# An expert's up half ahead of the convolution, its two limits apart, and one product moved from GpSimd to VectorE

### What is the reference?

```python
# Mamba: u = silu(conv4(u)); dt = softplus(...); B, C from u
h = exp(dt[:, :, None] * A) * h + (dt * u)[:, :, None] * B[:, None, :]   # state by state
y = einsum('bdn,bn->bd', h, C)
y = (y + u * D) * silu(z)
# expert (dense over 512 tokens, weight 0 where a token doesn't route to it)
gate = minimum(x[..., ::2], 7.0)
up   = clip(x[..., 1::2], -7.0, 7.0)
inter = (up + 1.0) * gate * sigmoid(1.702 * gate)
out  += (inter @ down + down_bias) * weight
```

### What was edited?

Three things move. TensorE makes the up half in slot 1 ahead of the convolution, instead of in slot 2 behind it. ScalarE puts one decay between the two limits of the up half: the lower limit stays at r = 0, the upper one is a function of its own at r = 1. The product of silu and routing weight (`weight_gate`) leaves GpSimd, where it stood in slot 0 of the next chunk, and is done by VectorE in slot 3 of the same chunk, behind the third scan (r = 2); what it waits for is the same.

```diff
@@ tensor, loop over k and s
-                    if s == 2 and k > K0:
-                        loop_up(k - K0 - 1)
                     if s == 3 and k + 2 < NCH:
                         dt_step(k + 2)
                     b_step(m + 2)
...
                         mean_part(k)
+                    if s == 1 and k > K0:
+                        loop_up(k - K0 - 1)
                     if s == 1 and k + 2 < NCH:
                         u_step(k + 2)
@@ scalar
                 act.wait_ge(s_lup, n + 1)
                 nc.scalar.activation(WD_[:, 0, :], WD_[:, 0, :], ACT.Relu, bias=BUL[:, e, m:m + 1]).then_inc(s_lu1, 1)
+
+            def limit_up_above(n):
                 act.wait_ge(s_lu1, n + 1)
                 nc.scalar.activation(WD_[:, 0, :], WD_[:, 0, :], ACT.Relu, scale=-1.0, bias=C14[:]).then_inc(s_lu2, 1)
...
                         if k > K0 and s == 2 and r == 0:
                             limit_up(k - K0 - 1)
+                        if k > K0 and s == 2 and r == 1:
+                            limit_up_above(k - K0 - 1)
...
             limit_up(2 * NLOOP - 1)
+            limit_up_above(2 * NLOOP - 1)
@@ vector
+            def weight_gate(n):
+                dve.wait_ge(s_lsg, n + 1)
+                dve.wait_ge(s_wl, 16 * (n // 2 + 1))
+                if n:
+                    dve.wait_ge(s_lin, n)
+                nc.vector.tensor_tensor(SGW[:], SGL, WR[:], ALU.mult).then_inc(s_lsw, 1)
...
+                        if k >= K0 and s == 3 and r == 2:
+                            weight_gate(k - K0)
@@ gpsimd
-            def weight_gate(n):
-                pool.wait_ge(s_lsg, n + 1)
-                pool.wait_ge(s_wl, 16 * (n // 2 + 1))
-                if n:
-                    pool.wait_ge(s_lin, n)
-                nc.gpsimd.tensor_tensor(SGW[:], SGL, WR[:], ALU.mult).then_inc(s_lsw, 1)
...
-                if s == 0 and k > K0:
-                    weight_gate(k - K0 - 1)
-            weight_gate(2 * NLOOP - 1)
```

### Where does the old version spend its time?

The page is one execution under the profiler, slowest core; times in us unless marked ns, Lnnn a source line. Parts: engine busy times, 40 slices in busy tenths (PEclk is TensorE's granted clock), DMA queues, the critical chain, the costliest instruction groups (busy, mean ns, idle before and its releaser), DMA issues.

```text
span 645.9 us, 6291 instructions
## 1 busy us (share of the span) xinstructions
PE 474.2 (73%) x1572; PEld 179.9 (28%) x1572; DVE 559.0 (87%) x629; ACT 427.3 (66%) x719; POOL 506.8 (78%) x160
## 2 busy tenths in 40 slices
PE   4646695868686668686888686878687878669596
PEld 3413141423232323131323132323232323123142
DVE  3539999999999999989897989798989997998653
ACT  3645958677686476777767786678667866784520
POOL 0027988989898679899979798979897989799900
PEclk9866778868787798798888888879787988888699
DMA  5198291928274619193828293728372937291011
GB/s 199 53 235 209 64 215 32 217 68 175 79 151 114 124 40 199 57 181 89 199 78 178 72 215 94 161 73 215 89 166 68 219 94 162 69 219 48 9 50 42
DMA packets 36492, 81.04 MB, mean 125 GB/s; under 512 B 5024, under 2 KB 6960, under 8 KB 34152
## 3 DMA queue, kind: packets, MB, share of 16 engines
q1 hardware_dynamic: 36312, 80.28, 52.1%
q10 hardware_dynamic: 144, 0.36, 0.2%
HBM read 68.22 MB, written 12.40 MB: 125 GB/s over the span
## 4 chain that ended last, share of the span: by engine, by line
DVE 34%; PE 25%; issue 20%; ACT 15%; POOL 3%; DMA 2%; SPq 1%; DVEq 0%; ACTq 0%; POOLq 0%
DVE HS L1018 19%; DVE DB L1000 6%; PE WPU L468 5%; ACT DA L749 4%; PE BQ L507 4%; PE YP L531 3%; PE YP L525 3%; PE WPD L433 3%; ACT L868 3%; ACT L862 3%; DVE WPD L986 2%; DVE LG L977 2%; DVE WPD L984 2%; POOL PR L1190 2%; DMA DTREP<-scr_dt 1%
## 5 line engine op out<-in xcount | busy, mean ns | idle before, releaser
L1190 POOL TENSOR_TENSOR PR<-HS,CREP 128x2048 f32<-128x2048 f32 x72 | 326.2, 4531 | 64.5 <-DVE HS L1018 64.5
L1018 DVE TENSOR_TENSOR_SCAN HS<-DA,CARRY,DB 128x512 f32<-128x512 f32 (+1 forms) x256 | 302.6, 1205 | 23.0 <-ACT DA L749 22.4
L749 ACT ACTIVATE DA<-DTREP,AN 128x512 f32<-128x512 f32 x288 | 196.6, 686 | 109.7 <-DVE HS L1018 104.1
L1200 POOL TENSOR_TENSOR DB<-DUREP,BS 128x1024 f32<-128x1024 f32 x72 | 170.3, 2365 | 42.1 <-DMA DUREP<-scr_du 36.9
L507 PE MATMUL BQ<-U,WB 128*128 128x512 f32 x144 | 107.9, 841 | 72.1 <-DVE DB L1000 68.6
L531 PE MATMUL YP<-PR,PB 128*32 128x512 f32 x576 | 102.6, 732 | 20.3 <-POOL PR L1190 19.8
L1000 DVE TENSOR_TENSOR DB<-DUREP,BQ 128x1024 f32<-128x1024 f32 x72 | 86.1, 1196 | 7.5 <-DMA DUREP<-scr_du 7.1
L1018 DVE TENSOR_TENSOR_SCAN HS<-DA,HINIT,DB 128x512 f32<-128x512 f32 (+1 forms) x64 | 62.9, 998 | 8.3 <-ACT DA L749 8.2
L507 PEld LDWEIGHTS BQ<-U,WB 128*128 128x128 f32 x144 | 29.5, 235 | 119.1 <-DVE DB L1000 101.5
L493 PE MATMUL WPD<-U,WDT 128*128 128x512 f32 x36 | 22.8, 718 | 36.9 <-issue 34.7
L468 PE MATMUL WPU<-XN,WU 128*128 128x256 f32 (+1 forms) x190 | 41.7, 367 | 2.6 <-DVE XN L908 2.6
(11 more groups left out here) (155 smaller groups left out, 555.9 us busy)
## 6 DMA issues: line engine op xcount, KB each, us to landing
DUREP<-scr_du SPq DMA_DIRECT2D x72, 256.0 KB, 4.5
DTREP<-scr_dt SPq DMA_DIRECT2D x72, 256.0 KB, 7.7
CREP<-scr_c SPq DMA_DIRECT2D x72, 256.0 KB, 10.5
scr_du<-DU SPq DMA_DIRECT2D x18, 256.0 KB, 2.0
scr_dt<-DTS SPq DMA_DIRECT2D x18, 256.0 KB, 2.1
GU<-in_gate_up SPq DMA_DIRECT2D x8, 512.0 KB, 9.1
X<-in_x SPq DMA_DIRECT2D x4, 576.0 KB, 6.7
DN<-in_down SPq DMA_DIRECT2D x8, 256.0 KB, 11.0
```

Source lines behind the costliest of these rows:

```text
L749: nc.scalar.activation(DA[:, n % RING_A, :], DTREP[k % 2][:, r, :], ACT.Exp, scale=AN[:, 4 * q + r:4 * q + r + 1]).then_inc(s_da, 1)
L1018: ins = nc.vector.tensor_tensor_scan(H[m % 2][:, r, cols], DA[:, n % RING_A, cols], DB[m % 2][:, r, cols], start[:, at:at + 1], ALU.mult, ...
L1190: nc.gpsimd.tensor_tensor(PR[m % 2][:], H[m % 2][:], CREP[k % 2][:, q, :].unsqueeze(1).to_broadcast([P, NR, T]), ALU.mult).then_inc(s_prod, 1)
L1200: nc.gpsimd.tensor_tensor(DB[m % 2][:, 2:4, :], DUREP[k % 2][:, 2:4, :], BS[m % 2][:].unsqueeze(1).to_broadcast([P, 2, T]), ALU.mult).then ...
```

### What were the times without the change?

| | |
|---|---|
| runs | 644.34 us median (643.84, 644.34, 647.43) |
| profiled execution | 648.16 us, span 645.9 us, mean granted TensorE clock 0.834 |
| VectorE (DVE) busy | 559.0 us (87%), 629 instructions |
| GpSimd (POOL) busy | 506.8 us (78%), 160 instructions |
| TensorE (PE) busy | 474.2 us (73%) |
| ScalarE (ACT) busy | 427.3 us (66%) |

### What did the forecast say?

VectorE was taken to bound chunks 6 to 17: 0.9 us gained less 0.6 us for the product, 0.3 us net over 9 or 10 chunks, about 3 us. With 1 us from GpSimd: 644.3 - 3 - 1, about 640.5 us, range 636 to 646.

### What happened to the run time?

Run time went up by 1.1%.

The changed kernel took 651.88 us (median; 650.19 to 654.49) beside 644.38 us of the kernel before. The ratio is 1.0108, 95% interval 1.007 to 1.0146. On another chip it was 652.35 beside 648.05 us, ratio 1.0071 (1.0034 to 1.0109). Single runs of the kernel before lay anywhere from 641.71 to 650.5 us, the shorter ones at the higher granted clock (642.03 us at 0.856, 649.79 us at 0.831), so ratios are safer to read here than differences.

A forecast was written before the change was run, and what follows sets the result against it.

The forecast's parts named there:

- That VectorE bounds chunks 6 to 17, and that the up half made earlier gives back about 0.9 us a chunk at VectorE's two waits: Chunks 6 to 17, VectorE nearly always busy: ScalarE reaches the table switches about 0.9 us earlier, gaining that per chunk.
- What the product costs on VectorE: Product of silu and weight behind the wait for the tables: 0.67 us, about 0.6 us net of overlap, per chunk.
- That nearly everything VectorE takes on is paid for there: At the moved product, VectorE has no slack left, so its about 0.6 us net counts against the 0.9 us gain.
- The 1 us from GpSimd's relief in the last chunk: 1.31 us leaves GpSimd each chunk, counting only in the last, where GpSimd is full: about 1 us gained.
- The rival that I named, a lower clock and a copy of B that holds the table switches: Only 0.69 us a chunk returns; twelve 0.6 us products and a lower TensorE clock outweigh it: about 646 us.
- The wait for the routing weights: At VectorE's moved product: the prediction names no such wait and charges only the product, about 0.6 us net.

### Why the prediction missed

640.5 us was forecast, faster, and the kernel became slower, about 652 us. The main cause: the product of silu and routing weight, moved to VectorE, reads both of its inputs from SBUF, and there it is held up while a GpSimd instruction is under way. It took 1.2 to 1.4 us on average and up to 2.46 us in two profiles of the changed kernel, where 0.67 us had been forecast.

- **That VectorE bounds chunks 6 to 17, and that the up half made earlier gives back about 0.9 us a chunk at VectorE's two waits, over 9 or 10 chunks:** right, as far as shown. With the new order of TensorE and of the two limits alone, the kernel took 639.87 us beside 647.0 (ratio 0.9879, interval 0.9822 to 0.9935), 7 to 8 us less, where 8 to 9 us had been forecast. In its profile the idle time between 300 and 556 us fell from 5.5 us to nothing ahead of the combine (the product of gate half and up half), and from 17.8 to 16.5 us ahead of the scans: 0.85 us a chunk, nearly all of it at the combine. ScalarE waited 6.5 us there for the copy of B, which stands ahead of the table switches, beside 0.7 us before; what that wait took away isn't shown.
- **What the forecast left out of this gain:** the clock. The kernel before took 649.79 us in a run at a mean granted clock of 0.831 and 642.03 us in one at 0.856, and all runs of the new order alone lay at 0.855 to 0.858 (636.5 to 640.32 us). So a part of the 7 to 8 us can have come with the clock; no run holds it fixed.
- **What the product costs on VectorE:** the step that failed. I priced it at 0.67 us, 0.6 us net, from the gating product of the same size. That product reads one of its inputs from PSUM; the moved one reads both from SBUF, and GpSimd is in the middle of its drive when the product starts. In the profile after, it started at 292.25 us, GpSimd's instruction ended at 293.83, and it ended at 294.38; in another chunk it ended again 0.55 us behind GpSimd. Its length ran from 0.69 to 2.13 us there, up to 2.46 us in a second profile of the same kernel. The forecast charged 0.6 us in 9 or 10 chunks, 5 to 6 us of time. Measured against the new order alone, the product cost 1.9 and 2.3% in the two measurements, 12 to 15 us.
- **The main cause, shown.** With its second input taken from PSUM at the same place, the product took 0.66 to 0.69 us all twelve times, ten times with a GpSimd instruction under way at its start. The kernel took 643.37 us; the changed kernel, on another chip, took 652.35 us. The ratios to the kernel before, each taken on its own chip, are 0.995 and 1.0071. Product and the waiting ahead of it took 8.1 + 4.0 = 12.1 us of VectorE instead of 16.9 + 3.2 = 20.1 us. Those 8.0 us match the 1.2% of time that came back, about 8 us (10 us against the first measurement, 1.0108). With both inputs in SBUF but no GpSimd instruction beside it, the product was as short: 0.66 to 0.69 us, five times in the kernel that had the old order and only the product moved. What stays with the input in PSUM is 0.7% above the new order alone, about 5 us: the price forecast by size was about right, and without the hold the kernel came 0.5% below the one before, where 0.6% had been forecast. The Trainium skill, SBUF — State Buffer, section "Who interferes with whom", says that a VectorE instruction with two SBUF inputs contends with a GpSimd instruction that reads SBUF, that whichever issues first has the shared ports for its whole length, and that one with at most one SBUF input, outside the two-port performance modes, doesn't contend. The trace agrees on both sides: 2.13 us with two inputs in SBUF, 0.66 us with one.
- **That nearly everything VectorE takes on is paid for there:** right in direction. The product where GpSimd is idle (0.70 us each) gave 644.18 us, against 639.87 us with the product on GpSimd: 4 us by the medians, 6 us by the ratios (0.9973 and 0.9879), for 8.4 us of added work. I don't know which part of it was hidden where.
- **The 1 us from GpSimd's relief in the last chunk:** it didn't come. From the start of GpSimd's fourth drive from the end to the end of its last product with C there were 34.6 us before (579.03 to 613.60 us) and 35.8 us after (581.45 to 617.27 us), though 2.6 us of work had left the stretch. Two of its products with C now waited for VectorE's last scan, which stands behind the moved product, 1.94 and 1.82 us. Ahead of the first of them, the moved product had itself waited 2.00 us for its weights:

```profile
583.77 0.69 DVE L1078 TENSOR_TENSOR SGW<-PA,WR 128x512 f32<-128x512 f32 x1 [2.00 <-DMA WR<-scr_w]
...
585.74 4.53 POOL L1204 TENSOR_TENSOR PR<-HS,CREP 128x2048 f32<-128x2048 f32 x1 [1.94 <-DVE HS L1023]
```

- **The rival that I named, a lower clock and a copy of B that holds the table switches:** not what happened. The mean granted clock was 0.846 after and 0.834 before, and the new order gained. The time came out above even that rival's 646 us.
- **The wait for the routing weights,** which the forecast put at nothing, is in the profile after (2.4 us in eight chunks) and cost nothing by itself: with the weights loaded first it fell from 3.2 to 0.6 us, the held product grew by as much, and the time was 652.23 against 652.35 us.

The two halves of the change therefore pull apart: the order alone gives -1.2%, the product alone +1.6%. Together they gave +0.7 and +1.1% in two measurements, against a sum of the parts of +0.4%. The intervals (each half a per cent or so to either side) hardly tell these apart. The product was held a little longer under the new order (14.6 and 16.9 us busy in two profiles) than with the old one (13.8 us), but no run isolates that difference. With the old order five of the twelve products met no GpSimd instruction, with the new order none.

### What carries over to other kernels?

Before an instruction is moved to VectorE beside a busy GpSimd, look at where its inputs lie. A row of the same shape is a fair price only if it has as many inputs in SBUF as the moved one, and if GpSimd was working beside it. Put such an instruction where GpSimd waits, or give it one input in PSUM. A change of several parts is priced part by part: here the part that gained 1.2% was buried under one that lost more.

### What was not expected of the hardware?

- A VectorE tensor_tensor of 128x512 float32 with both inputs in SBUF, started while a GpSimd tensor_tensor was under way, took up to 2.48 us instead of 0.66 to 0.69 us, and ended about 0.55 us behind GpSimd's. It took 0.66 to 0.69 us with one input in PSUM, and with both in SBUF where no GpSimd instruction ran beside it.
- Where GpSimd had started first, its own instructions weren't stretched: its drives took 2.34 to 2.40 us before and 2.33 to 2.39 us after, median 2.37 and 2.36 us. In the one case seen where VectorE's product started first, by 0.16 us, GpSimd's instruction took 4.87 us (median 4.53).
- The kernel before took 642 us in runs at a mean granted clock of 0.856 and 650 us at 0.831, and the new order of TensorE ran at 0.855 to 0.858 each time. Which of time and clock leads isn't shown.
- A wait that the profile names can be free because another one, which it shows as busy time, lies behind it: the held product counts as VectorE work, so taking the wait away only turned idle time into busy time.
